# Graph network with an attention layer: row gathers of both directions as one GpSimd stream

## The chip, the cores and the metric

One core of one Trainium2 chip. The metric is the device time of one execution in microseconds (us); of several executions the median is taken. The engines are named as in the profile: PE (TensorE, matrix products; PEld is its weight load), DVE (VectorE), ACT (ScalarE), POOL (GpSimd), SP (SyncE, used here only to issue DMAs). SBUF is the on-chip memory of 128 partitions, PSUM the accumulators that PE writes.

## The reference, cut to what matters

Four graph layers run over the same 3125 nodes and 50000 edges, each as `x = x + layer(relu(layernorm(x)))`. The change lies in the fourth, an attention layer with 4 heads of 32 features, which runs twice, once with `(src, dst)` and once with `(dst, src)`:

```
def _attention_aggregate(h_proj, sender, receiver, attn_vec, num_nodes):
    h_sender = h_proj[sender]
    h_receiver = h_proj[receiver]
    e = einsum(h_sender, attn_vec[:, :HD]) + einsum(h_receiver, attn_vec[:, HD:])
    e = leaky_relu(e, 0.2)
    e_max = segment_max(e, receiver)
    alpha = exp(e - e_max[receiver])
    alpha_sum = segment_sum(alpha, receiver)
    alpha = alpha / (alpha_sum[receiver] + 1e-8)
    return segment_sum(h_sender * alpha[..., None], receiver)
```

The two results, `h @ W_self` and a bias are added, normalised and added to x.

## The kernel before, in words

The edges were sorted earlier in the kernel so that a chunk of 128 edges (one per partition) has all its receivers in one tile of 128 nodes. Direction d = 0 has CH[0] = 416 chunks, direction 1 has 448. Eight chunks are a group (`GROUP`), so there are GR = 52 and 56 groups, two groups are a step of 16 slots (`SLOTS`; ST = 26 and 28), four groups are a lap (LP = 13 and 14). `T_att[d]` is a table in DRAM with a row of 140 float32 values per node: 128 projected features and the sender score of the 4 heads, each split into three bfloat16 parts.

For each direction three stages follow one another; the loop `for d in range(2)` on PE, DVE and ACT sets this order.

**The top stage** (`top_pe`, `top_dve`, `top_act` or `late_top_act`) finds for each chunk and head the maximum of the senders' scores per receiver. For each chunk the sender rows are fetched by one indirect DMA on POOL, which reads 128 row numbers and brings 128 rows of 560 bytes. PE turns the scores of a group (`turn`: eight transposes, L1098 in direction 0, L1100 in direction 1), ACT copies them to `sT` (L1049, L1074), DVE makes the mask of a group (`others`, L1145, 1.2 us), PE adds mask and scores in PSUM (`mask`: one 512-column product L1112 and four of 128 columns L1116 per chunk, into one of four banks) and DVE takes the maximum over 512 columns (`reduce`, L1154). PE waits before a chunk until DVE has reduced the chunk that had the bank (`reduced`), and DVE waits for PE's chunk (`masked_ready`).

**The guard stage** (`guard_*`) combines the maxima over chunks, spreads them over the edges and takes the exponential. It starts with whole-array DVE operations (L1188 to L1200), then runs over groups.

**The weighted stage** (`weighted_*`) brings the features of each group back from DRAM into `ring2` (four groups deep), DVE builds a one-hot (L1381) and scales the features (L1387), ACT casts (L1397, L1398), PE sums into the nodes (L1411, L1415 by way of L534) and reports with `weighed`.

How rows are gathered differs by direction:

- Direction 0: `round_pool` (L866) gathers into the 16 slots of `G`, half of them per group. Before the eight gathers of a half it waits for `idx_ready`: ACT copies the row numbers of the half into `idxbuf` (`indices`, L1041), and for this ACT waits until PE is done with the half (`used`) and until the features of the half's previous group are written to DRAM (`spilled`). SP writes them out (`spill_sp`, L1305) from rows with a gap, so in 512-byte pieces. `turn` and `mask` of one group follow each other on PE.
- Direction 1: when the last gather of direction 0 is issued, POOL goes on by itself with `ahead_pool` (L1322) in a ring of three groups (`ring1`), while the other engines are still in direction 0. For each group POOL copies the row numbers into `idxbuf1` (L1318), issues eight gathers, then for the group before waits for its landing, casts its scores to `sE` (L1329) and issues the write of its features itself (`send`, L1332). The scores of a group come to PE out of `sE` by an ACT copy (L1068), and PE turns group n+1 before it masks group n.

`back_sp` on SP (L1361) loads the features of a group into `ring2` once the group four before it is `weighed`. The tables are written by SP (L1463 to L1465) before all this, first `T_att[0]`, then `T_att[1]`.

```
p.wait_ge(idx_ready, 2 * i + half + 1)                               # round_pool, direction 0
a.wait_ge(used[half], SB[d] + 1 + i); a.wait_ge(spilled[half], spills)  # indices, direction 0
p.wait_ge(spilled1[b], 16 * i)                                       # ahead_pool, direction 1
```

Of the kernel before, what the change touches and what calls it, by code (L numbers as in the profile page):

```python
# [14 lines left out]
P = 128  # L15
# [83 lines left out]
def gnn_kernel(nc, edges, x_in, consts, steps, weights, bias_cols, bias_rows, attn, out):  # L99
    with ExitStack() as ctx:  # L100
# [50 lines left out]
        idxbuf = sb("idxbuf", [P, 2, GROUP], I32)  # L151
        idxbuf1 = sb("idxbuf1", [P, RING1, GROUP], I32)
# [62 lines left out]
        G = view(18816, SLOTS * ROW_ATT).rearrange("p (s f) -> p s f", s=SLOTS)  # L215
# [5 lines left out]
        ring2 = big[:, 0:RING2 * GROUP * D].rearrange("p (b j f) -> p b j f", b=RING2, j=GROUP)  # L221
# [34 lines left out]
        spill = [dram(f"spill{d}", [P, CH[d] * D]) for d in range(2)]  # L256
# [32 lines left out]
        idx_ready = sem("idx_ready")  # L289
        landed = [sem(f"landed{i}") for i in range(SLOTS)]  # L290
# [3 lines left out]
        gathers_begun = sem("gathers_begun")  # L294
        scatters_begun = sem("scatters_begun")
        spills_begun = sem("spills_begun")
# [24 lines left out]
        idx_copied, scores_here, scores_brought = sem("idx_copied"), sem("scores_here"), sem("scores_brought")  # L321
# [7 lines left out]
        spilled = [sem(f"spilled{i}") for i in range(2)]  # L329
# [529 lines left out]
        def round_pool(p, table, slots):  # L859
            def step(i):  # L860
                for half in range(2):
                    p.wait_ge(idx_ready, 2 * i + half + 1)
                    p.sem_inc(gathers_begun)
                    for j in range(GROUP):
                        s = half * GROUP + j
                        p.indirect_dma_start(out=slots[s], out_offset=None, in_=table[:, :],  # L866
                                             in_offset=bass.IndirectOffsetOnAxis(ap=idxbuf[:, half, j:j + 1], axis=0)) \
                            .then_inc(landed[s], 16)

            with p.Fori(0, ST[0]) as i:  # L870
                step(i)

# [160 lines left out]

        def top_act(a, d):
            def indices(i, half, spills=None):
                c = bass.ds(i * SLOTS + half * GROUP, GROUP)
                a.wait_ge(used[half], SB[d] + 1 + i)
                if spills is not None:

                    a.wait_ge(spilled[half], spills)  # L1040
                a.copy(idxbuf[:, half, :], idx[:, d, c]).then_inc(idx_ready, 1)  # L1041

            def step(i, more):
                for half in range(2):
                    a.wait_ge(sT_summed, 2 * (SB[d] + i) + half + 1)
                    c = bass.ds(i * SLOTS + half * GROUP, GROUP)
                    a.copy(sE[0][:, c, :], G[:, half * GROUP:(half + 1) * GROUP, D:])
                    at = (4 + 2 * half) * BANK
                    a.copy(sT[0:SPLIT * HEADS, half * GROUP:(half + 1) * GROUP, :],  # L1049
                           PS[0:SPLIT * HEADS, at:at + GROUP * P].rearrange("p (j e) -> p j e", j=GROUP)) \  # L1050
                        .then_inc(sT_ready, 1)
                    if more:
                        indices(i + 1, half, 16 * (SB[d] + i + 1))

            for half in range(2):
                indices(0, half)
            a.wait_ge(table["att1"], 32)
            with a.Fori(0, ST[d] - 1) as i:
                step(i, True)
            step(ST[d] - 1, False)  # L1060

        def late_top_act(a, d):
# [763 lines left out]
```

## Time and profile before

| | us |
|---|---|
| median of 3 runs | 3891.18 (3883.42 to 3916.75) |
| the profiled execution, its own time | 3879.82 |
| its span (first to last instruction) | 3878.1 |
| around the span | 1.7 |
| POOL busy | 1674.5 (43%) |
| PE busy | 2448.0 (63%) |
| DVE busy | 2411.5 (62%) |
| ACT busy | 850.4 (22%) |

The span is what the rows below add up to. "Busy" is the time in which an engine executes; waits do not count. A timeline row gives the start in us from the span's start, the duration in us, engine, line, operation, what it writes and reads, how many instructions were merged into the row, and in brackets the idle time before it with what ended that.

### The profile page before, as it was taken

What the parts mean: (1) busy time and instruction counts of PE and PEld (TensorE: products, weight loads), DVE (VectorE), ACT (ScalarE), POOL (GpSimd) and SP (SyncE); (2) the same over time, 40 slices, a digit from 0 to 9 for tenths busy, and PEclk for the clock granted to TensorE, in tenths of its full rate; (3) what the DMA queues carried; (4) which work ended last, traced back from release to release, by engine and by line L of the source; (5) the groups of instructions that cost most, each with busy time, mean ns of one, the idle gap of its engine ahead of it and who ended that gap; (6) DMA issues with size and microseconds to landing.
All of it is one profiled execution on the core that took longest, in us unless ns stands there. A gap on an engine that the chain in (4) does not pass through costs nothing.

```text
span 3878.1 us, 55460 instructions
## 1 busy us (share of the span) xinstructions
PE 2448.0 (63%) x16100; PEld 1531.4 (39%) x16104; DVE 2411.5 (62%) x3408; ACT 850.4 (22%) x1443; POOL 1674.5 (43%) x1465
## 2 busy tenths in 40 slices
PE   0688777776598998563343443443766667675663
PEld 0333333333345555233232322221666444444663
DVE  8998777767622025772343444445865667689877
ACT  0397333310102001200000000000533111113442
POOL 6300000000017777887455455557777777740000
PEclk9799999998799999786676777765588788885697
DMA  1000111133242320450422222223266332250252
GB/s 61 0 0 9 46 50 47 47 119 136 74 138 61 99 57 1 86 103 1 86 80 72 75 71 76 71 77 66 77 199 203 89 84 80 82 58 0 76 162 81
DMA packets 241699, 290.84 MB, mean 75 GB/s; under 512 B 120540, under 2 KB 187066, under 8 KB 241514
## 3 DMA queue, kind: packets, MB, share of 16 engines
q1 hardware_dynamic: 193066, 197.84, 16.8%
q0 software_dynamic: 48576, 92.23, 11.0%
q8 instruction: 37, 0.61, 0.1%
q14 instruction: 20, 0.16, 0.0%
HBM read 186.34 MB, written 82.70 MB: 69 GB/s over the span
## 4 chain that ended last, share of the span: by engine, by line
PE 34%; DVE 17%; issue 16%; POOL 15%; another core or an unknown queue 10%; ACT 5%; DMA 1%; DVEq 1%; ACTq 1%; SPq 0%; PEld 0%; PEldq 0%; POOLq 0%
POOL order L1490 15%; PE PS L534 13%; PE PS L1116 6%; PE PS L1112 5%; PE PS L658 5%; ACT arena L510 3%; DVE arena L1154 3%; DVE arena L555 2%; DVE arena L1211 2%; PE PS L472 1%; ACT arena L1049 1%; PE PS L1257 1%; DVE arena L371 1%; DVE arena L1387 1%
## 5 line engine op out<-in xcount | busy, mean ns | idle before, releaser
L1490 POOL DMA_INDIRECT order<-arena x400 | 570.5, 1426 | 1121.8 <-issue 1121.8
L534 PE MATMUL PS<-arena 128*128 128x400 f16 (+2 forms) x4320 | 762.9, 332 | 268.0 <-issue 92.7
L1154 DVE TENSOR_REDUCE arena<-PS 128x512 f32 (+1 forms) x864 | 558.7, 688 | 588.0 <-remote 287.9
L1112 PE MATMUL PS<-big_id,arena 128*128 128x512 bf16 x864 | 407.3, 471 | 554.5 <-ACT arena L1049 269.0
L534 PEld LDWEIGHTS PS<-arena 128*128 128x128 f16 (+2 forms) x4320 | 472.5, 143 | 547.0 <-issue 344.1
L1322 POOL DMA_INDIRECT arena<-T_att,idxbuf x448 | 513.5, 1146 | 165.0 <-issue 121.1
L866 POOL DMA_INDIRECT arena<-T_att,idxbuf x416 | 393.8, 947 | 380.9 <-ACT idxbuf L1041 240.0
L1116 PE MATMUL PS<-arena,pick 128*128 128x128 bf16 x3456 | 405.1, 251 | 0.0
L1116 PEld LDWEIGHTS PS<-arena,pick 128*128 128x128 bf16 x3456 | 324.9, 115 | 151.3 <-issue 86.8
L658 PE MATMUL PS<-arena 128*128 128x512 f16 (+1 forms) x1575 | 316.3, 361 | 94.6 <-issue 81.9
L555 DVE TENSOR_SCALAR arena<-arena 128x1600 f16<-128x1600 f16 x448 | 269.6, 634 | 121.8 <-PE PS L534 112.5
L1112 PEld LDWEIGHTS PS<-big_id,arena 128*128 128x128 bf16 x864 | 96.7, 112 | 626.6 <-DVE arena L1154 465.1
L658 PEld LDWEIGHTS PS<-arena 128*128 128x128 bf16 x1575 | 147.4, 99 | 260.2 <-issue 106.7
L1381 DVE TENSOR_TENSOR arena<-cst,key 128x1024 f32<-128x1024 f32 x108 | 132.3, 1225 | 127.2 <-PE PS L534 92.4
L510 ACT ACTIVATE arena<-arena 125x128 f16<-125x128 f16 x600 | 186.1, 388 | 77.7 <-DVE arena L489 72.2
L746 DVE TENSOR_TENSOR arena<-arena 128x3200 f32<-128x3200 f32 x48 | 167.7, 3494 | 31.7 <-DMA arena<-A 31.3
L1257 PE MATMUL PS<-ident_b,arena 128*128 128x128 bf16 x864 | 111.1, 310 | 88.6 <-issue 67.0
L484 DVE TENSOR_SCALAR arena<-arena 125x448 f16<-125x448 f16 x400 | 160.2, 425 | 0.2 <-PE PS L534 0.2
L844 PE MATMUL PS<-arena 128*128 128x400 f16 x800 | 146.8, 337 | 10.8 <-DVE arena L821 8.8
L947 PE MATMUL PS<-arena,W 128*128 (+1 forms) x384 | 138.7, 521 | 21.0 <-DVE arena L977 9.5
L1291 ACT COPY arena<-PS 128x1024 bf16<-128x1024 bf16 x108 | 109.3, 1012 | 165.5 <-PE PS L1257 157.8
L1074 ACT COPY arena<-PS 12x1024 bf16<-12x1024 bf16 x56 | 56.1, 1001 | 405.3 <-PE PS L1100 219.0
(250 smaller groups left out, 3122.7 us busy)
## 6 DMA issues: line engine op xcount, KB each, us to landing
arena<-spill SPq DMA_DIRECT2D x108, 512.0 KB
arena<-A SPq DMA_DIRECT2D x50, 800.0 KB
spill<-arena POOLq DMA_DIRECT2D x56, 512.0 KB
spill<-arena SPq DMA_DIRECT2D x52, 512.0 KB
A<-arena SPq DMA_DIRECT2D x50, 400.0 KB, 2.3
arena<-A SPq DMA_DIRECT2D x50, 400.0 KB
arena<-T_att,idxbuf POOLq DMA_INDIRECT x864
order<-arena POOLq DMA_INDIRECT x400
```

The costliest lines, as they stand in the source:

```text
L484: v.tensor_scalar(A0[g][:, j, :], steps_h[0:EP, 0:CH[1]], sort_v[:, 0, c], None, ALU.is_equal)
L510: last = a.activation(B0[:, g, j, k, :], eq0[:, g, j, :], ACT.Copy, scale=sort_v[:, 2 + k, c])
L534: return t.matmul(where, lhsT, rhs, start=False, stop=True, skip_group_check=True)
L555: v.tensor_scalar(oh_d[s], steps_h, dst_in[:, bass.ds(RING_D * i + s, 1)], None, ALU.is_equal) \
L658: last = t.matmul(PS[:, a0:a1], narrow[s][:, k, :], strips[g % RING][:, a0:a1], start=(k == 0 and s == 0), stop=(k == TILES - 1 and s == S ...
L746: last = v.tensor_tensor(deg_sum, deg_sum, strips[g % RING], ALU.add)
L866: p.indirect_dma_start(out=slots[s], out_offset=None, in_=table[:, :], in_offset=bass.IndirectOffsetOnAxis(ap=idxbuf[:, half, j:j + 1], ax ...
L1112: t.matmul(PS[:, bank:bank + BANK], OHb[:, s, :], big_id[:, :].unsqueeze(1).to_broadcast([P, HEADS, P]), start=True, stop=False, skip_grou ...
L1116: last = t.matmul(PS[:, bank + hd * P:bank + (hd + 1) * P], pick[:, hd, :], sT[:, s, :], start=False, stop=True, skip_group_check=True)
L1154: v.tensor_reduce(cmax[d][:, :, bass.ds(i * SLOTS + half * GROUP + j, 1)].rearrange("p h k -> p (h k)"), PS[:, bank:bank + BANK].rearrange ...
L1322: p.indirect_dma_start(out=ring1[:, b, j, :], out_offset=None, in_=T_att[d][:, :], in_offset=bass.IndirectOffsetOnAxis(ap=idxbuf1[:, b, j: ...
L1490: p.indirect_dma_start(out=order0[:, :], out_offset=bass.IndirectOffsetOnAxis(ap=addr[:, j:j + 1], axis=0), in_=packed[:, j:j + 1], in_off ...
```

## The change

One stream `stream_pool` on POOL gathers all 108 groups of both directions into `ring1`, written out without a loop, with the row numbers read straight from `idx`. The gathers of group n are followed by the cast of the scores of group n-1 (`keep`; KEEPS is 1), and POOL waits until this cast is done before it goes on. Before group n it also waits until group n-3 is written out and cast. The stream starts when both tables are written and the order of direction 0 is there. SP writes every group out (`spill_sp`) as soon as it has landed, as whole rows of 140 values (4480 bytes per partition), to one array `spill`. Both directions use what was `late_top_act` and the direction-1 order of PE's `turn` and `mask`. `idxbuf`, `idxbuf1`, `G`'s slots, the 16 `landed` semaphores, `round_pool`, `ahead_pool` and `back_sp` go. The loads into `ring2` (rows of 140 instead of 128 values) are issued by ACT: three ahead of the loop, and the one for group n+3 behind the casts of group n.

```
 def top_act(a, d):                       # now for both directions
     def bring(i, half):
-        n = 2 * i + half
-        a.wait_ge(scores_here, n + 1)
-        a.wait_ge(sT_summed, 2 * SB[d] + n - 1)
+        n = GB[d] + 2 * i + half
+        a.wait_ge(scores_here, KEEPS * n + KEEPS)
+        a.wait_ge(sT_summed, n + 1)
         a.copy(score_buf[:, half, :, :], sE[d][...]).then_inc(scores_brought, 1)
...
 def top_pe(t, d):
-    if d == 0:
-        with t.Fori(0, ST[d]) as i:
-            for half in range(2):
-                turn(i, half)
-                mask(i, half)
+    turn(0, 0)
+    with t.Fori(0, ST[d] - 1) as i:
+        turn(i, 1)
+        mask(i, 0)
+        turn(i + 1, 0)
+        mask(i, 1)
...
+def stream_pool(p):
+    def gather(n, part):
+        d, b = int(n >= GR[0]), n % RING1
+        if n == 0 and part == 0:
+            p.wait_ge(order0_ready, 1)
+            for name in ("att0", "att1"):
+                p.wait_ge(table[name], 32)
+        if n >= RING1 and part == 0:
+            p.wait_ge(spilled1[b], 16 * (n // RING1))
+            p.wait_ge(scores_here, KEEPS * (n - RING1 + 1))
+        for j in range(part * GROUP // KEEPS, (part + 1) * GROUP // KEEPS):
+            k = (n - GB[d]) * GROUP + j
+            p.indirect_dma_start(out=ring1[:, b, j, :], out_offset=None, in_=T_att[d][:, :],
+                                 in_offset=bass.IndirectOffsetOnAxis(ap=idx[:, d, k:k + 1], axis=0)) \
+                .then_inc(landed1[b], 16)
+    def keep(n, part):
+        d, b = int(n >= GR[0]), n % RING1
+        g = (n - GB[d]) * GROUP + part * GROUP // KEEPS
+        w = GROUP // KEEPS
+        if part == 0:
+            p.wait_ge(landed1[b], 16 * GROUP * (n // RING1 + 1))
+        p.tensor_copy(sE[d][:, g:g + w, :], ring1[:, b, part * w:(part + 1) * w, D:]).then_inc(scores_here, 1)
+        p.wait_ge(scores_here, KEEPS * n + part + 1)
+    for n in range(ALL_GROUPS):
+        for part in range(KEEPS):
+            gather(n, part)
+            if n:
+                keep(n - 1, part)
+    for part in range(KEEPS):
+        keep(ALL_GROUPS - 1, part)
+def spill_sp(sp):
+    with sp.Fori(0, ALL_GROUPS // RING1) as i:
+        for b in range(RING1):
+            sp.wait_ge(landed1[b], 16 * GROUP * (i + 1))
+            c = bass.ds((i * RING1 + b) * (GROUP * ROW_ATT), GROUP * ROW_ATT)
+            sp.dma_start(spill[:, c], ring1[:, b, :, :].rearrange("p j f -> p (j f)")) \
+                .then_inc(spilled1[b], 16)
...
 def weighted_act(a, d):
+    for b in range(RING1):
+        a.wait_ge(spilled1[b], 16 * len(range(b, GB[d] + GR[d], RING1)))
+    def bring(i, b):
+        a.wait_ge(weighed, GB[d] + RING2 * i + b + 1)
+        c = bass.ds((GB[d] + i * RING2 + b) * (GROUP * ROW_ATT), GROUP * ROW_ATT)
+        a.dma_start(ring2[:, b, :, :].rearrange("p j f -> p (j f)"), spill[:, c]).then_inc(back[b], 16)
...
+    for b in range(RING2 - 1):
+        bring(0, b)
+    with a.Fori(0, LP[d] - 1) as i:
+        for b in range(RING2):
+            cast(i, b)
+            bring(i + 1 if b else i, (b - 1) % RING2)
```

## Rows read from the trace of the kernel before

**Rows 1.** Busy time of each engine by stage; first row: the columns.
```profile
core 0: us, PE busy (x) PEld busy (x) DVE busy (x) ACT busy (x) POOL busy (x), PEclk, DMA share, GB/s
...
1883.00:2669.00 786.00, 342.26 (x2484) 213.68 (x2485) 326.96 (x461) 70.90 (x154) 418.86 (x446) 0.69 0.30 76
2669.00:2814.00 145.00, 81.73 (x855) 71.05 (x854) 130.75 (x143) 55.50 (x54) 114.69 (x84) 0.51 0.25 73
2814.00:3018.00 204.00, 139.47 (x1254) 131.78 (x1253) 121.88 (x104) 76.92 (x106) 154.95 (x147) 0.85 0.62 195
...
3028.00:3499.00 471.00, 328.32 (x2688) 202.64 (x2686) 343.37 (x507) 65.26 (x110) 307.14 (x350) 0.82 0.34 75
...
3647.00:3831.00 184.00, 127.82 (x1350) 120.45 (x1349) 133.43 (x115) 83.96 (x113) 0.00 (x0) 0.99 0.46 149
```

**Rows 2.** Direction-0 gathers: ns min/median/max, first and last start; waits (us, times).
```profile
L866 POOL DMA_INDIRECT arena<-T_att,idxbuf x416: 938/944/1211, 1882.6 to 2632.8; - x139
...
  ACT idxbuf L1041: 240.0, 26
```

**Rows 3.** Timeline of POOL in direction 0, end of one burst of gathers and next.
```profile
2204.55 0.94 POOL L866 DMA_INDIRECT arena<-T_att,idxbuf  x1 [0.30 <-issue]
2215.26 0.94 POOL L866 DMA_INDIRECT arena<-T_att,idxbuf  x1 [9.76 <-ACT idxbuf L1041]
...
2234.67 0.94 POOL L866 DMA_INDIRECT arena<-T_att,idxbuf  x1 [0.31 <-issue]
```

**Rows 4.** Timeline of DVE around the burst of gathers that begins at 2215.26.
```profile
2218.24 1.29 DVE L1154 TENSOR_REDUCE arena<-PS 128x512 f32 x2 [0.68 <-PE PS L1116]
...
2228.24 0.69 DVE L1154 TENSOR_REDUCE arena<-PS 128x512 f32 x1 [2.49 <-remote]
2232.54 0.69 DVE L1154 TENSOR_REDUCE arena<-PS 128x512 f32 x1 [3.60 <-remote]
2238.22 1.29 DVE L1154 TENSOR_REDUCE arena<-PS 128x512 f32 x2 [4.99 <-remote]
```

**Rows 5.** Timeline of POOL in direction 1, between the gathers of two groups.
```profile
3111.93 0.28 POOL L1329 CAST W<-arena 128x96 f32 x1
3112.99 0.94 POOL L1332 DMA_DIRECT2D spill<-arena  x1 [0.78 <-POOL W L1329]
3113.93 0.21 POOL L1318 COPY idxbuf<-idx 128x8 int32 x1
3114.94 0.98 POOL L1322 DMA_INDIRECT arena<-T_att,idxbuf  x1 [0.81 <-POOL idxbuf L1318]
```

**Rows 6.** Direction-1 gathers (L1322) alone, by stage: length, POOL busy (count).
```profile
2669.00:2814.00 145.00, 97.39 (x61) 0.51 0.25 73
2814.00:3018.00 204.00, 127.26 (x107) 0.85 0.62 195
3040.00:3440.00 400.00, 244.62 (x240) 0.81 0.35 81
```

**Rows 7.** The chain in order of time: the second table's DMA, start and length.
```profile
1874.39 16.04 DMA T_att<-parts
```

**Rows 8.** DVE's reductions (L1154) alone, with and without gathers beside them.
```profile
3040.00:3440.00 400.00, 229.13 (x361) 0.81 0.35 81
3459.00:3499.00 40.00, 33.58 (x56) 1.00 0.04 14
```

**Rows 9.** Timelines of DVE and POOL: a mask beside a gather.
```profile
3236.47 1.22 DVE L1145 TENSOR_TENSOR arena<-cst,key 128x1024 bf16<-128x1024 f32 x1
...
3237.04 1.50 POOL L1322 DMA_INDIRECT arena<-T_att,idxbuf  x1 [0.81 <-POOL idxbuf L1318]
```

**Rows 10.** Timeline of POOL in the guard stage, a long gather.
```profile
2699.05 5.28 POOL L1322 DMA_INDIRECT arena<-T_att,idxbuf  x1 [0.30 <-issue]
```

**Rows 11.** Weighted stage: ACT's timeline in direction 1; SP's issues, ns min/median/max.
```profile
3705.36 0.63 ACT L1397 COPY exs<-arena 128x96 bf16 x1 [2.09 <-DVE arena L1381]
...
L1361 SPq DMA_DIRECT2D arena<-spill x108: 332/333/373, 2806.9 to 3816.8; - x108
```

More of the change, by code:

```diff
@@ L255, in gnn_kernel @@
         T_att = [dram(f"T_att{d}", [NP_, ROW_ATT]) for d in range(2)]
-        spill = [dram(f"spill{d}", [P, CH[d] * D]) for d in range(2)]
+        spill = dram("spill", [P, sum(CH) * ROW_ATT])
         dve_step, act_step, pool_step = sem("dve_step"), sem("act_step"), sem("pool_step")
@@ L1031, in chain_dve @@
                     elu_dve(v, 8 + 6 * i + 4 + X + 1, X, "fc2", agg2T[:, :, cols(i, X)], ("res2", 4 * i + 2 + X + 1))
+        KEEPS = 1
         def top_act(a, d):
[L1035 to L1062, printed above, removed]
             def bring(i, half):
-                n = 2 * i + half
-                a.wait_ge(scores_here, n + 1)
-                a.wait_ge(sT_summed, 2 * SB[d] + n - 1)
+                n = GB[d] + 2 * i + half
+                a.wait_ge(scores_here, KEEPS * n + KEEPS)
+                a.wait_ge(sT_summed, n + 1)
                 a.copy(score_buf[:, half, :, :], sE[d][:, bass.ds(i * SLOTS + half * GROUP, GROUP), :]) \
@@ L1119, in mask @@
                 t.nop().then_inc(used[half], 1)
-            if d == 0:
-                with t.Fori(0, ST[d]) as i:
-                    for half in range(2):
-                        turn(i, half)
-                        mask(i, half)
-            else:
-                turn(0, 0)
-                with t.Fori(0, ST[d] - 1) as i:
-                    turn(i, 1)
-                    mask(i, 0)
-                    turn(i + 1, 0)
-                    mask(i, 1)
-                turn(ST[d] - 1, 1)
-                mask(ST[d] - 1, 0)
-                mask(ST[d] - 1, 1)
+            turn(0, 0)
[4 more added lines that the diff above has]
+                mask(i, 1)
+            turn(ST[d] - 1, 1)
+            mask(ST[d] - 1, 0)
+            mask(ST[d] - 1, 1)
             for half in range(2):
@@ L1282, in guard_act @@
         def guard_act(a, d):
-            for half in range(2):
-                a.wait_ge(spilled[half], 16 * ST[0])
             with a.Fori(0, LP[d]) as i:
@@ L1310, in ahead_pool @@
-        def ahead_pool(p, d):
-            p.wait_ge(self_summed, 1)
-            def gather(i, b, first=False):
-                if not first:
-                    p.wait_ge(spilled1[b], 16 * i)
-                c = bass.ds((i * RING1 + b) * GROUP, GROUP)
-                p.tensor_copy(idxbuf1[:, b, :], idx[:, d, c]).then_inc(idx_copied, 1)
-                p.wait_ge(idx_copied, i * RING1 + b + 1)
-                p.sem_inc(gathers_begun)
-                for j in range(GROUP):
+        ALL_GROUPS = sum(GR)
@@ L1336, in ahead_pool @@
-            turns, odd = GR[d] // RING1, GR[d] % RING1
-            for b in range(RING1):
-                gather(0, b, True)
-                if b:
-                    send(0, b - 1)
-            with p.Fori(1, turns) as i:
-                for b in range(RING1):
-                    gather(i, b)
-                    send(i if b else i - 1, (b - 1) % RING1)
-            for b in range(odd):
-                gather(turns, b)
-                send(turns if b else turns - 1, (b - 1) % RING1)
-            send(turns - (odd == 0), (odd - 1) % RING1)
@@ L1465, in _ @@
                 sp.dma_start(rows[:, :, D:], parts[:, d, :, :]).then_inc(table[f"att{d}"], 16)
-            spill_sp(sp, 0)
-            for d in range(2):
-                back_sp(sp, d)
+            spill_sp(sp)
             sp.wait_ge(x_final, 1)
@@ L1494, in _ @@
             pool_link(p.memset(sT, 0.0))
-            p.wait_ge(table["att0"], 32)
-            round_pool(p, T_att[0], [G[:, s, :] for s in range(SLOTS)])
-            p.wait_ge(table["att1"], 32)
-            ahead_pool(p, 1)
+            p.wait_ge(self_summed, 1)
+            stream_pool(p)
         @block.vector
```

91 lines of the change are left out of this document (19 added, 72 removed).

## The prediction, made before the changed kernel ran

> **What bounds the kernel now.** The table by stage comes first [rows 1]. The attention layer takes 1948 us of the 3878.1: direction 0 has a top stage of 786 us (1883 to 2669), a guard stage of 145 and a weighted stage of 204, direction 1 has a top stage of 471, a guard stage of 148 (3499 to 3647) and a weighted stage of 184. In the first top stage no engine is full (POOL 419 of 786 us, PE 342, DVE 327), although direction 1 does more groups in 471. So a loop of waits bounds it. The view of the gathers' line names the loop [rows 2]: POOL stood 240 us, 26 times, waiting for ACT's copy of the row numbers, so once in a step of two groups. The timeline shows one such wait [rows 3]: the last gather of a burst ends at 2205.49, the next starts at 2215.26. The copy waits for PE, PE for DVE, and a period of two groups is 786/26 = 30.2 us, 15.1 us a group.
>
> There is a second thing to see, and it decides this change. Beside a burst of gathers DVE's reductions thin out [rows 4]: after 2218.24 and its neighbours they come at 2228.24, 2232.54 and only at 2238.22, about 4.3 us apart though each takes 0.69, and two come at once 2.6 us after the burst's last gather has ended (2234.67 + 0.94 = 2235.6 [rows 3]). In direction 1, where POOL makes a break of about 3 us between groups of eight gathers [rows 5], 361 reductions fit in 400 us, 8.9 us per group of eight; as soon as POOL is through, 56 fit in 40 us, 5.7 us per group [rows 8]. So gathers slow the consumers down, and breaks between them give the time back.
>
> **Part 1: the period of the stream.** A gather takes 0.944 us (the median) and 0.30 us pass before the next [rows 2, 3]. Eight make 8 x 0.944 + 7 x 0.30 = 9.65 us. Between two groups of direction 1 there are now the cast 0.28, a gap of 0.78, the issue of the write 0.94, the copy of the row numbers 0.21 and a gap of 0.81 [rows 5]: 3.02, together 12.7 us. The write goes to SP and the copy goes away; what stays is the cast and one gap behind its own semaphore, 0.28 + 0.8 = 1.08. That gives 10.7 us. To it comes what DVE does to gathers: the mask L1145, 1.22 us, overlaps a gather that took 1.50 [rows 9], and over the stage 240 gathers took 244.6 us, 1.02 each [rows 6], 0.6 us more per eight. The stream's period beside a top stage is 11.3 us. Bounds: 10.7 (no overlap) and 12.7 (the break does not shrink). A GpSimd instruction written out 864 times costs nothing extra in this sum; the 0.30 us gap is the same inside and outside loops as far as these rows go, and the upper bound covers it.
>
> The Trainium skill (GPSIMD Engine Reference, Key points) says that GpSimd shares its SBUF interfaces with VectorE and contends with instructions that have two SBUF inputs, which speaks against a denser stream; the trace agrees [rows 9]. By that rule alone, with the mask's full 1.22 us lost in each group, the period would be 11.9 us.
>
> **Part 2: top stage of direction 0.** The stream waits for both tables; the second has landed at 1874.4 + 16.0 = 1890.4 [rows 7], against 1882.6 for the first gather now [rows 2], so it starts 8 us later. The scores of group 51 are kept behind the gathers of group 52: 1890.5 + 53 x 11.3 = 2489.4. Then ACT's copy, PE's eight transposes, ACT's copy to sT and two groups of masks and reductions follow; I take 2 + 2 x 8 = 18 us from the pace of rows 8. The stage ends at about 2507, against 2669: **162 us less**. This holds while the consumers need less than 11.3 us a group. Their pace beside the new stream is the number that no row shows. In direction 1 a period of 13.3 us (400 us for 30 groups) holds 12.0 reductions; the change takes 1.9 us of quiet out of it, in which at the free pace of 0.71 us some 2.7 would have been made. So 9.3 in 11.4 us, 9.8 us a group; I take **10 us**. The lower bound is 5.7 (no gather beside). The upper one is the spacing in the burst of direction 0, 4.3 us per reduction, 34 us a group [rows 4]. I take the value near the direction-1 rows because there too POOL breaks behind every eight gathers; but the break kept is a third of the one there, and the burst of rows 4 had only a short halt in its middle.
>
> The Trainium skill (SBUF — State Buffer, Who interferes with whom) says that a VectorE tensor_reduce never contends on trn2 and that PE and ACT wait on nobody. Rows 8 do not agree: 8.9 against 5.7 us a group. What the time would be by that rule stands with the rivals.
>
> **Part 3: guard and weighted stage of direction 0.** 349 us now, already with a stream beside them [rows 1]. Their work is unchanged. The stream beside them is denser: direction 1's weighted stage without gathers takes 184/56 = 3.29 us a group, direction 0's 204/52 = 3.92, so 33 us are paid for the stream now; if it is 15% denser I count **6 us more**. The loads into ring2 move from SP to ACT, behind a wait for `weighed`; behind that wait stand ACT's casts of the next group. ACT stands idle 2.09 us before such a cast, and an issue takes SP 0.33 us [rows 11]. The load of group n+3 waits for group n-1, and the next cast needs a one-hot that DVE makes only after group n-1 too, so I take nothing; the bounds are 0 and 0.6 us a group, and a gain is excluded since SP had nothing else to do. A load grows from 4096 to 4480 bytes per partition, 9%; the DMA share is 0.62 and 0.46, so it stays hidden.
>
> **Part 4: the stream behind 2489.** 55 groups of direction 1 remain: 55 x 10.7 = 588 us, plus what gathers now lose in the guard stage (61 took 97.4 us, 39.8 over 0.944 each, one of them as long as 5.28 us [rows 6, 10]) and in the weighted one (107 took 127.3, 26.3 over), plus 0.6 for some 31 groups: 588 + 40 + 26 + 19 = 673. It ends at 3162.
>
> **Part 5: top stage of direction 1.** It starts at 2507 + 349 + 6 + 10 (the output step between the stages) = 2872 and never lacks rows: the stream is then some 26 groups ahead. For 290 us it runs beside the stream at 10 us a group, 29 groups; the other 27 at 5.7 make 154, and the last masks 5. The sum is 449; now it is 471: **22 us less**. The guard and weighted stages of direction 1 have no gathers beside them, before or after; nothing changes.
>
> **Sum**, against the profiled execution's own 3879.8 us (its span 3878.1 and 1.7 around it): -162 + 6 - 22 = -178, so 3879.8 - 178 = **3702 us**. The median of the three runs, 3891.2, is 11 us above that execution; the new median may lie above mine by as much, which the range covers. A measurement of this kernel tells about 1% (39 us) from no change.
>
> **The rivals.**
> - **The consumers starve (slower).** The 1.1 us break may be too short to give back what the gathers hold up: in rows 4 a release came 2.6 us after the last gather. Then POOL runs free, for it never waits for PE or DVE, only for its own casts and the writes, and the consumers crawl until it is through, at about 3150. With 22 us a group (2.6 us per reduction and the mask), the first top stage ends at 1914 + 52 x 22 = 3058, 389 later than now; guard and weighted stage then run almost without gathers, 33 less; the second top stage runs entirely free, 56 x 5.7 and some 20 at its two ends = 338, 133 less: 389 - 33 - 133 = +223, **4103 us**. It is slower than now from 17.5 us a group on. For it: rows 4. Against it: rows 8, which had the same eight gathers at a stretch.
> - **Halfway.** Every second break releases: 14.4 us a group. First top stage to 2663, 6 less than now; guard and weighted 6 more; second top stage 136 us at 14.4 (9.4 groups), then 46.6 at 5.7 and 10 at the ends: 411, 60 less: **3820 us**.
> - **The stream stays at 12.7 us** (fetching the long code, or the gap behind the cast grows): first top stage 53 x 1.4 = 74 us longer than forecast; the stream then ends 156 us later, near 3318, and the second top stage, at its present 8.9 us a group beside it, takes 458 us, 9 more: **3785 us**. This is also the case in which the change does not do what it says.
> - **ACT's waits delay the casts** by 0.6 us in each of 108 groups: 65 us on the forecast, **3767 us**. Against it the 2.09 us of idle time [rows 11].
> - **Reductions at 5.7 us beside gathers**: the second top stage takes 320 us instead of 449: **3573 us**. Against it rows 8. By the Trainium skill (SBUF — State Buffer, Who interferes with whom) this would be the case.
>
> **How the numbers follow.** Forecast 0.48, starving 0.16, halfway 0.16, longer stream 0.09, ACT 0.07, no contention 0.02, something near no change 0.02. The forecast's own range is 3660 to 3755 (period 10.7 to 11.9, consumers 8.9 to 11.5). The range that is to hold the time 8 times in 10 reaches to the halfway case and into the mild end of starving: 3655 to 3920. Faster by over 1%: 0.48 + 0.14 + 0.09 + 0.07 + 0.02 = 0.80, less 0.02 for cases that add up, 0.78. Within 1%: 0.06. Slower: 0.16.
>
> **What would show it.** In the new profile the wait of POOL for ACT's copy is gone; in the timeline, groups of gathers start 10.7 to 11.9 us apart; 416 gathers of direction 0 end near 2480 and all near 3160; the first top stage ends near 2507, DVE makes eight reductions in about 11 us there, and in the second top stage first about 10, then 5.7 us a group. ACT's idle time before L1397's copy stays above 1 us. I am wrong if reductions beside the stream come more than 2 us apart on average, or if the gathers of a group are over 12 us apart.

## The result and the profile after

The changed kernel takes **4382.32 us** (median of 10 runs, 4380.46 to 4389.48); the kernel before, run beside it, 3895.04 (10 runs, 3870.66 to 3916.75). The ratio is 1.1253, with a 95% interval of 1.1227 to 1.128: 12.5% slower. The forecast was 3702 us, faster, with a range up to 3920. It was wrong in sign, and the time lies outside the range. Ratios here and below are to the kernel before, run beside each kernel, and leave out runs over 1.5% above the fastest of their kernel, which of all runs shown are two of e2's four.

Read the profile of the changed kernel as that of before was read, by stage first. Its span is 4377.2 us against 3878.1, 499.1 more. The columns are those of [rows 1]:

```profile
1888.00:3370.00 1482.00, 326.39 (x2504) 178.81 (x2504) 336.81 (x486) 61.26 (x104) 855.00 (x972) 0.58 0.30 84
3370.00:3485.00 115.00, 73.57 (x832) 67.30 (x832) 105.09 (x119) 55.50 (x54) 0.00 (x0) 0.50 0.04 15
3485.00:3650.00 165.00, 116.42 (x1216) 109.94 (x1218) 122.17 (x105) 75.90 (x104) 0.00 (x0) 0.98 0.54 170
3666.00:3998.00 332.00, 299.60 (x2672) 168.56 (x2670) 331.19 (x507) 63.38 (x108) 0.00 (x0) 1.00 0.00 0
3998.00:4147.00 149.00, 84.81 (x907) 74.89 (x907) 137.69 (x144) 58.37 (x57) 0.00 (x0) 0.51 0.03 12
4147.00:4330.00 183.00, 127.09 (x1349) 120.33 (x1347) 132.44 (x115) 83.94 (x113) 0.00 (x0) 0.99 0.53 166
```

The first top stage takes 1482 us where it took 786, with the same work in it: PE 326 us busy against 342, DVE 337 against 327. POOL is busy for 855 us in that one stage and for none behind it, so the whole stream of both directions lies inside the first top stage. By the first and last reduction of each stage: the first top stage ends 674 us later than before (3347 for 2673), from there to the first reduction of direction 1 are 38 us less (319 for 357), the second top stage takes 137 less (331 for 468), and what follows it takes the same 380. 674 - 38 - 137 = 499: the whole difference.

How fast the consumers go beside the stream and behind it is seen from DVE's reductions alone (line L1094 answers to L1154 of [rows 8]; length, DVE busy and count, clock, DMA share, GB/s):

```profile
2400.00:3000.00 600.00, 27.74 (x40) 0.50 0.36 103
...
3200.00:3300.00 100.00, 82.44 (x137) 1.00 0.00 0
```

40 reductions in 600 us beside the stream, one in 15 us, 120 us a group. With the stream over, 137 in 100 us, 5.8 us a group. TensorE's granted clock is at 0.50 of 2.4 GHz, its lower level of 1.2 GHz, while it has next to nothing to run, and at the upper one afterwards. That is no cause: the products of a chunk take 1.03 us at the lower level (2507.49 to 2508.52 below) and 0.61 at the upper (3200.09 to 3200.70), and a chunk beside the stream takes 15.

The timelines show the same from near by. POOL, between two groups (its gaps are the counterpart of [rows 5]):

```profile
2498.11 0.95 POOL L1253 DMA_INDIRECT arena<-T_att,idx  x1 [0.30 <-issue]
2499.06 0.27 POOL L1263 CAST W<-arena 128x96 bf16<-128x96 f32 x1
2502.62 0.96 POOL L1253 DMA_INDIRECT arena<-T_att,idx  x1 [3.29 <-remote]
...
2511.39 0.95 POOL L1253 DMA_INDIRECT arena<-T_att,idx  x1 [0.30 <-issue]
2512.34 0.28 POOL L1263 CAST W<-arena 128x96 bf16<-128x96 f32 x1
2512.89 0.96 POOL L1253 DMA_INDIRECT arena<-T_att,idx  x1 [0.27 <-issue]
```

DVE at the same time, and then PE:

```profile
2506.74 0.69 DVE L1094 TENSOR_REDUCE arena<-PS 128x512 f32 x1 [9.14 <-issue]
2538.35 0.69 DVE L1094 TENSOR_REDUCE arena<-PS 128x512 f32 x1 [30.92 <-issue]
2551.64 0.69 DVE L1094 TENSOR_REDUCE arena<-PS 128x512 f32 x1 [12.60 <-remote]
```
```profile
2507.49 0.61 PE L1058 MATMUL PS<-big_id,arena 128*128 128x512 bf16 x1 [8.80 <-issue]
2507.89 0.63 PE L1062 MATMUL PS<-arena,pick 128*128 128x128 bf16 x4
2539.10 0.61 PE L1058 MATMUL PS<-big_id,arena 128*128 128x512 bf16 x1 [30.58 <-DVE arena L1094]
```

DVE waits 30.92 us for the next chunk, PE 30.58 us for DVE, and what either executes is over in one or two microseconds. No engine is busy; "issue" means that the profile shows nothing that was waited for.

The first four chunks show what is late. All four banks are free then, so PE needs nobody:

```profile
1919.88 0.60 PE L1058 MATMUL PS<-big_id,arena 128*128 128x512 bf16 x1
...
1922.83 0.63 PE L1062 MATMUL PS<-arena,pick 128*128 128x128 bf16 x4
```
```profile
1928.80 0.69 DVE L1094 TENSOR_REDUCE arena<-PS 128x512 f32 x1 [48.26 <-remote]
1943.51 0.69 DVE L1094 TENSOR_REDUCE arena<-PS 128x512 f32 x1 [14.02 <-remote]
1956.87 0.69 DVE L1094 TENSOR_REDUCE arena<-PS 128x512 f32 x1 [12.67 <-issue]
1970.16 0.69 DVE L1094 TENSOR_REDUCE arena<-PS 128x512 f32 x1 [12.60 <-remote]
```

PE's row of all four chunks is over at 1923.46; DVE begins their reductions 5.3, 20.1, 33.4 and 46.7 us after that. The other way nothing is late: PE starts the fifth chunk at 1929.55, 0.06 us after the first reduction (1928.80 + 0.69) has freed its bank. It is the same for all 66 reductions between 2000 and 3000 us: each begins 38 to 77 us (median 54) after the end that the trace gives for the chunk's last product, and PE starts the next chunk in that bank 0.06 us after it. Without gathers (3150 to 3340) the first distance is 0.9 to 2.2 us. So PE is not kept from starting; late is the end of its work or the word of it, by some 54 us for the four chunks under way. Which of the two, the trace does not tell, since it measures the starts of products and models their ends.

The break between two groups of gathers, 1.08 us in the forecast, is 0.55 (2512.89 - 2512.34), except where POOL hears late of its own cast: at 2502.62 it had stood 3.29 us. (The write of the group that had held the slot was over 19 us before, so it was not that wait.) With these the 51 breaks of direction 0 have a mean of 1.37 us.

### The profile page after: what moved, and what is told of

It is laid out like the page before. It is cut to its first block, busy times and chain, and to the rows that moved or that the text cites. A ratio compares the mean times of both kernels' runs of the same rounds, so it can differ in the third digit from the quotient of the medians.

```text
span 4377.2 us, 54605 instructions
## 1 busy us (share of the span) xinstructions
PE 2374.9 (54%) x16100; PEld 1440.7 (33%) x16104; DVE 2384.6 (54%) x3408; ACT 840.9 (19%) x1391; POOL 1526.7 (35%) x1405
## 4 chain that ended last, share of the span: by engine, by line
PE 30%; another core or an unknown queue 19%; issue 17%; DVE 15%; POOL 13%; ACT 4%; DVEq 1%; DMA 1%; ACTq 0%; SPq 0%; PEldq 0%; POOLq 0%
POOL order L1424 13%; PE PS L526 12%; PE PS L1058 6%; PE PS L650 5%; PE PS L1062 4%; ACT arena L502 3%; DVE arena L1151 2%; DVE arena L1094 2%; DVE arena L547 2%; PE PS L464 1%; DVE arena L363 1%; PE PS L1197 1%; DVE arena L478 1%; PE PS L912 0%
## 5 line engine op out<-in xcount | busy, mean ns | idle before, releaser
L1094 DVE TENSOR_REDUCE arena<-PS 128x512 f32 (+1 forms) x864 | 534.3, 694 | 1155.0 <-remote 838.3
L1058 PE MATMUL PS<-big_id,arena 128*128 128x512 bf16 x864 | 356.9, 413 | 1138.0 <-issue 575.3
L1253 POOL DMA_INDIRECT arena<-T_att,idx x864 | 824.9, 955 | 383.5 <-issue 257.6
L526 PE MATMUL PS<-arena 128*128 128x400 f16 (+2 forms) x4320 | 743.7, 326 | 261.3 <-issue 125.6
L526 PEld LDWEIGHTS PS<-arena 128*128 128x128 f16 (+2 forms) x4320 | 454.8, 137 | 541.1 <-issue 336.7
L1058 PEld LDWEIGHTS PS<-big_id,arena 128*128 128x128 bf16 x864 | 83.8, 97 | 1281.2 <-DVE arena L1094 689.4
L1026 ACT COPY arena<-PS 12x1024 bf16<-12x1024 bf16 x108 | 108.2, 1002 | 1606.9 <-remote 1040.4
L1062 PE MATMUL PS<-arena,pick 128*128 128x128 bf16 x3456 | 356.5, 229 | 0.0
L1062 PEld LDWEIGHTS PS<-arena,pick 128*128 128x128 bf16 x3456 | 282.2, 103 | 117.0 <-issue 25.6
L1323 ACT CAST arena<-arena 128x1024 bf16<-128x1024 f32 x108 | 140.2, 1299 | 0.0
```

The costliest lines, as they stand in the source:

```text
L526: return t.matmul(where, lhsT, rhs, start=False, stop=True, skip_group_check=True)
L1058: t.matmul(PS[:, bank:bank + BANK], OHb[:, s, :], big_id[:, :].unsqueeze(1).to_broadcast([P, HEADS, P]), start=True, stop=False, skip_grou ...
L1062: last = t.matmul(PS[:, bank + hd * P:bank + (hd + 1) * P], pick[:, hd, :], sT[:, s, :], start=False, stop=True, skip_group_check=True)
L1094: v.tensor_reduce(cmax[d][:, :, bass.ds(i * SLOTS + half * GROUP + j, 1)].rearrange("p h k -> p (h k)"), PS[:, bank:bank + BANK].rearrange ...
L1253: p.indirect_dma_start(out=ring1[:, b, j, :], out_offset=None, in_=T_att[d][:, :], in_offset=bass.IndirectOffsetOnAxis(ap=idx[:, d, k:k + ...
```

## The experiments

All are edits of the changed kernel. A time without a number of runs is that of one run. The count to compare is that of reductions between 2000 and 3000 us, 66 in the changed kernel; where the first top stage is over by then, between 2000 and 2400. What is called POOL's own break is the time from the end of a group's last gather to the next group's first when no signal is late, read from POOL's timeline.

**e1: one `sem_inc` ahead of each eight gathers.** The kernel before had one there (`gathers_begun`), and the change took it away with its gap of 0.8 us.

```
+                for _ in range(1):
+                    p.sem_inc(pauses)
                 for j in range(part * GROUP // KEEPS, (part + 1) * GROUP // KEEPS):
```

> One increment of an unused semaphore before every eight gathers, as the kernel before had it: the break between groups of gathers should grow from 0.55 us to about 1.1, the length that the prediction counted on. Theory A (the length of POOL's break decides how many signals of PE reach DVE and ACT): the first top stage, 1450 us in the changed kernel, is clearly shorter, 700 to 1200 us, and the time 3850 to 4250. Theory B (the traffic of the rows decides): no change, 4370 to 4400. Theory C (the number of breaks decides, not their length): no change either.

Measured 4386.43 us. The break is now the 1.09 us that the forecast had assumed, as POOL's timeline shows:

```profile
2199.28 0.28 POOL L1266 CAST h<-arena 128x96 bf16<-128x96 f32 x1
2200.37 0.96 POOL L1256 DMA_INDIRECT arena<-T_att,idx  x1 [0.81 <-issue]
```

There are 72 reductions where 66 were. So the missing half microsecond is not what failed: with POOL's own break as forecast the consumers starve all the same.

**e2: five of them.**

```
-                for _ in range(1):
+                for _ in range(5):
```

> Five such increments: a break of about 3 us, as in direction 1 of the kernel before, and a period of 12.7 to 13 us. Theory A: reductions come at 8.5 to 10 us a group beside the stream, the first top stage takes 690 to 720 us, the time is 3770 to 3840, faster than both kernels. Theory B: the same bytes a fifth more slowly, the consumers still starve, 4300 us or more. Theory C: 4370 us or more, plus 0.

Measured 4193.63 us (median of 4 runs, 4142.77 to 4208.91); the ratio to before, from the two runs 4142.77 and 4179.93, is 1.0728 (1.0646 to 1.0809). The rows here are of the run of 4208.91. The break is 1.41 us, and there are four times the reductions of e1:

```profile
2000.00:3000.00 1000.00, 192.61 (x284) 0.54 0.36 100
```

A third of a microsecond more per group takes some 200 us off the program. The length of the break counts, though this is still slower than before.

**e4: two gathers at a stretch** (`KEEPS = 4`: the cast is done in four parts, each behind two gathers).

```
-        KEEPS = 1
+        KEEPS = 4
```

> KEEPS = 4: a short break (cast and 0.27 us) behind every two gathers instead of every eight, four times as many breaks. Theory A: a short break lets hardly anything through, 4300 us or more (up to 4500, as the stream gets longer). Theory C: signals pass four times as often, one per 3.5 us instead of one per 14 us, the first top stage takes below 1250 us and the time is below 4200.

Measured 4322.82 us, 127 reductions. There are four breaks in a group, but of 0.49 us each. More quiet in sum than in e2 (1.96 us against 1.41), and less than half the reductions. So the sum of the quiet does not decide by itself. But eight gathers and their gaps still take 11.17 us here, as in the changed kernel, and 11.29 in e2; the run does not tell whether the quiet must come in one piece or the stream must be slower than 11.17.

**e5: narrow rows.** The stream fetches the 48 bytes of scores from a table of their own instead of the row of 560; the features are not fetched.

```
-    p.indirect_dma_start(out=ring1[:, b, j, :], out_offset=None, in_=T_att[d][:, :],
+    p.indirect_dma_start(out=ring1[:, b, j, D:], out_offset=None, in_=T_narrow[d][:, :],
```

> The gathers fetch only the 12 scores of a row (48 bytes instead of 560) from a narrow table; the features are not fetched, so the weighted stages work on other data. Same number of gathers, same row numbers, a twelfth of the bytes. Theory A: nothing changes in the first top stage, 1400 to 1500 us, the time stays at 4350 to 4390. Theory B: the consumers no longer starve, 3600 to 3800 us.

Measured 4384.06 us, 67 reductions, though the mean rate of all DMAs in the stretch falls from 102 to 55 GB/s:

```profile
2000.00:3000.00 1000.00, 46.43 (x67) 0.50 0.20 55
```

The bytes that the gathers bring do not matter. The number of rows per gather, 128, was not varied.

**e7, e8, e12, e13: longer breaks**, by 12, 25, 8 and again 12 `sem_inc`.

> Twelve increments before every eight gathers. By the two runs before, the first costs 0.54 us and each further one 0.08, so the break is 2.0 us. Theory A (length of the break; reductions per 1000 us beside the stream so far: 67 at 0.55 us, 72 at 1.1, 284 at 1.4): 500 to 800 per 1000 us, time 3850 to 4050. If it is not the length but something in these instructions, the number stays at 284 and the time at 4200.

> Twenty-five increments: a break of about 3.0 us, the length that direction 1 of the kernel before had, period 12.7 to 13.2 us. Theory A: 850 to 950 reductions per 1000 us (direction 1 of the kernel before: 90 in 100 us), first top stage 690 to 720 us, time 3770 to 3850, faster than the kernel before. Otherwise the break alone is not what made direction 1 quick, and the write issued by POOL had a part: over 3950 us.

> Eight increments: a break of 1.6 us, between 1.4 (346 reductions of the first direction beside the whole stream, 4194 us) and 2.0 (the consumers keep pace, 3755 us). Theory A with a steep edge: either near 3740 to 3800 (edge below 1.6) or 3850 to 4100 (edge above).

> The kernel with twelve increments again, timed: 3740 to 3775, ratio to the kernel before 0.96 to 0.975, better than the one with twenty-five.

e7 took 3755.26 us. The edit and nothing else turns a 12.5% loss into a gain; in four runs, as e13, it is **3757.94 us** (3732.56 to 3779.61), ratio 0.9694 (0.9641 to 0.9747), faster than both kernels. e12 (8) took 3803.96, e8 (25) 3803.35 (4 runs, 3795.24 to 3818.4; ratio 0.9801, 0.9756 to 0.9846, a gain of about 2%). POOL's break in e13 is 1.95 us:

```profile
2201.58 0.27 POOL L1266 CAST h<-arena 128x96 bf16<-128x96 f32 x1
2203.53 0.97 POOL L1256 DMA_INDIRECT arena<-T_att,idx  x1 [1.68 <-issue]
```

and the reductions come beside the gathers as well as in the break; DVE's timeline:

```profile
2201.61 0.69 DVE L1095 TENSOR_REDUCE arena<-PS 128x512 f32 x1 [2.13 <-remote]
2204.56 0.69 DVE L1095 TENSOR_REDUCE arena<-PS 128x512 f32 x1 [2.26 <-PE PS L1063]
2205.42 0.69 DVE L1095 TENSOR_REDUCE arena<-PS 128x512 f32 x1 [0.16 <-PE PS L1063]
2206.27 0.69 DVE L1095 TENSOR_REDUCE arena<-PS 128x512 f32 x1 [0.16 <-issue]
```

Its stages, for [rows 1]:

```profile
1894.00:2541.00 647.00, 343.63 (x2496) 231.30 (x2496) 334.22 (x466) 61.17 (x104) 435.46 (x484) 0.71 0.35 95
...
2915.00:3351.00 436.00, 321.47 (x2667) 194.25 (x2665) 339.69 (x503) 63.06 (x106) 252.28 (x262) 0.86 0.33 78
```

The first top stage takes 647 us, 139 less than before, and the second 436, 35 less. This is the picture that the forecast drew for the change itself.

In the first top stage the stream sets the pace, so its eight reductions per period are a ceiling. How fast the consumers can go is seen in the second, where rows are in store. DVE's reductions there, in e12 and then in e13:

```profile
2940.00:3230.00 290.00, 125.19 (x193) 0.70 0.39 95
```
```profile
2940.00:3230.00 290.00, 175.34 (x276) 0.83 0.31 91
```

That is 12.0 us a group in e12 and 8.4 in e13 (9.2 in e7, the same kernel; 8.8 in e10; 7.8 in e8). With a break of 1.65 us the consumers are still held up in part.

**e10: the break filled with work.** A `memset` of 1.70 us on POOL in the break, which POOL waits for.

```
                 p.wait_ge(scores_here, KEEPS * n + part + 1)
+                p.memset(spare[:, :], 0.0).then_inc(spare_done, 1)
+                p.wait_ge(spare_done, KEEPS * n + part + 1)
```

> Behind the cast of every group POOL fills an unused tile (about 1.7 us) and waits for it: a break of 2.4 to 2.6 us in which POOL works nearly all the time but issues no gather. If a break between gathers is enough, whatever POOL does in it: 600 to 900 reductions per 1000 us, time 3800 to 4000. If POOL has to be idle: below 150 per 1000 us, time over 4300.

Measured 3774.31 us.

```profile
2200.33 1.70 POOL L1267 MEMSET spare<- 128x1920 bf16 x1
2202.30 0.97 POOL L1255 DMA_INDIRECT arena<-T_att,idx  x1 [0.27 <-POOL spare L1267]
```

POOL writes SBUF in the break, and the consumers keep pace: 258 reductions in 400 us, eight in each period of 12.42 us. So it is the absence of gathers that they need, not an idle POOL. (The period is longer as well.)

**e14: the quiet in two pieces**, six `sem_inc` ahead of every four gathers.

```
+                    if j % 4 == 0:
+                        for _ in range(6):
+                            p.sem_inc(pauses)
```

> Six increments before every four gathers: two breaks of about 1.2 and 1.5 us per group instead of one of 2.0, more quiet time in all, each break shorter. If the length of the single break decides: starved in part, 3900 to 4200. If the share of quiet time decides, or that a burst is no longer than four gathers: 3740 to 3790.

Measured 4186.49 us, 348 reductions. But POOL's timeline shows no second break: the gap ahead of the fifth gather stays at 0.30 us, and only the one ahead of the first has grown, to 1.21 behind the cast. A `sem_inc` is hidden under the gather that runs, until POOL has to wait for the cast. This run is therefore one more length of the single break, 1.49 us, and says nothing about two.

**e16: a `sem_inc` ahead of each gather**, meant to lengthen the 0.30 us gaps.

```
+                    p.sem_inc(pauses)
                     k = (n - GB[d]) * GROUP + j
```

> One increment before every gather: each gap between gathers 0.8 us instead of 0.30, gathers 1.75 us apart, no long break. If one PE instruction passes per gather whatever the gap: 1000 / (12 x 1.75) = 48 reductions per 1000 us, less than now, and the time is over 4700. If the gap decides how many pass: over 130 per 1000 us.

Measured 4371.5 us, 78 reductions. For the same reason it lengthened none of them (they stand at 0.30 in its timeline), and it is e1 over again. Whether a longer gap between single gathers would help stays open.

**e9, e11, e15: what is late on PE's side.** e9 tells DVE of the chunks in pairs, so there is one signal for two. e11 makes one of a chunk's four pick products (the scores of three heads are left out of the maximum). e15 makes each of them twice.

```
-                    last.then_inc(masked_ready, 1)
+                    if j % 2:
+                        last.then_inc(masked_ready, 2)
```
```
-                    for hd in range(HEADS):
+                    for hd in range(1):
```
```
+                        for _ in range(2):
                             last = t.matmul(PS[:, bank + hd * P:bank + (hd + 1) * P], pick[:, hd, :], sT[:, s, :],
```

> The stream of the changed kernel with its 0.55 us break; PE tells DVE of two chunks at a time (one signal worth two, behind the second chunk) and DVE waits once for both. The work is the same. If signals of PE are what comes through once per some 14 us: two reductions per signal, 120 to 150 per 1000 us instead of 67, first top stage some 100 to 150 us shorter. If PE's products themselves are held up: still 60 to 75 per 1000 us, time 4380.

> The changed kernel with its 0.55 us break; of the four products per chunk that add the scores of a head only the one of head 0 is left, so PE does two products per chunk instead of five (maxima of the other heads are those of the mask alone). The run with pairs kept 66 reductions per 1000 us although it needed half the signals. If what creeps beside the gathers is PE's own stream of weight loads and products: 66 x 5 / 2, so 120 to 170 reductions per 1000 us, time 4250 to 4330. If it is a delay of a chunk's result as a whole, whatever is in it: 60 to 75, time 4370 to 4390.

> Every product with pick twice, nine products per chunk instead of five (the maxima are of mask plus twice the score). The rule to test: beside the stream PE gets through one instruction (a weight load or a product) per gather, 1.25 us. Counted with the transpose of the chunk: 12 instructions per chunk in the changed kernel are 15.1 us, 66 reductions per 1000 us; 6 with two products are 7.5 us, 133 per 1000. Here it is 20: 25 us per chunk, 40 reductions per 1000 us. If the pace is bound by signals or by whole chunks instead: 55 to 70.

Measured 4380.84, 4316.93 and 4410.98 us, with, in this order:

```profile
2000.00:3000.00 1000.00, 42.58 (x66) 0.50 0.36 102
```
```profile
2000.00:3000.00 1000.00, 92.15 (x133) 0.50 0.36 102
```
```profile
2000.00:3000.00 1000.00, 27.70 (x40) 0.50 0.34 101
```

Half the signals change nothing. The number of PE's instructions changes the rate in inverse proportion. A chunk costs PE one weight load and one product for the mask, for each pick product, and for its transpose: 12 instructions in the changed kernel, 6 in e11, 20 in e15. 66 x 12 = 792, 133 x 6 = 798, 40 x 20 = 800 in 1000 us: each time the work of one PE instruction is passed on in 1.25 us on average, whatever it computes. (Weight loads and products come in pairs, so one pair in 2.5 us says the same.) The gathers of a group start 1.25 us apart too (0.945 + 0.30), but with the breaks there are 710 of them in these 1000 us, one in 1.41. So it is not one instruction per gather, and no run varied the distance of gathers; the like numbers may be chance.

In the changed kernel PE starts the instructions of a chunk together. In e15, where the chunks of the four banks are 72 loads and products, it comes to a stop itself:

```profile
2505.85 0.59 PE L1058 MATMUL PS<-big_id,arena 128*128 128x512 bf16 x1 [1.83 <-issue]
2509.35 0.27 PE L1063 MATMUL PS<-arena,pick 128*128 128x128 bf16 x1 [2.91 <-issue]
2510.76 0.27 PE L1063 MATMUL PS<-arena,pick 128*128 128x128 bf16 x1 [1.14 <-issue]
2512.86 0.27 PE L1063 MATMUL PS<-arena,pick 128*128 128x128 bf16 x1 [1.83 <-issue]
```

Between 2496 and 2549 us the products start 1.4 to 3.5 us apart, within a chunk too, where there is no bank to wait for. A full queue of instructions that have been started and are not yet reported as done would look like this; that is a reading, and nothing here shows such a queue.

**The lengths side by side.** The period is the mean from one group of gathers to the next in direction 0; reductions per period are the count times the period.

| kernel | POOL's own break (us) | period (us) | reductions per period | time (us) |
|---|---|---|---|---|
| changed | 0.55 | 11.15 | 0.7 | 4382.32 |
| e4, four breaks | 0.49 | 11.17 | 1.4 | 4322.82 |
| e1 | 1.09 | 11.14 | 0.8 | 4386.43 |
| e2 | 1.41 | 11.29 | 3.2 | 4193.63 |
| e14 | 1.49 | 11.44 | 4.0 | 4186.49 |
| e12 | 1.65 | 11.87 | 7.9 | 3803.96 |
| e7 | 1.96 | 12.02 | 7.9 | 3755.26 |
| e10 | 2.31 | 12.42 | 8.0 | 3774.31 |
| e8 | 3.0 | 13.12 | 8.0 | 3803.35 |

Eight reductions per period is keeping pace with the stream. Between a break of 1.41 and one of 1.65 us the rate goes from 3.2 to 7.9. Behind that a longer break costs period in the first top stage: 1.1 us more of it in each of 52 groups (e8 against e7) is 57 us of stream in direction 0, and e8's first top stage indeed ends 53 us later (2599 for 2546). Part of it comes back behind: to the first reduction of direction 1 e8 needs 24 us less (354 for 378), in the second top stage 11 more (460 for 449); 53 - 24 + 11 = 40, the whole difference of the two profiled runs. e12 ends its first top stage 15 us ahead of e7 (2531) and loses 29 and 35 us in the same two stretches (407 and 484). These are single profiled runs, and the four runs of e13 lie 47 us apart, so of the times behind 1.65 us only e8 against e13 (45 us, four runs each, without overlap) is clear.

Break and period grow together from e2 on. Eight gathers, seven gaps and the own break add up to 10.2 us in the changed kernel, 10.7 in e1 and in e4, 11.1 in e2 and in e14 and 11.3 in e12. So these runs fit two accounts alike: a break must be long enough, or the stream must by itself be slower than the 11.1 us below which no kernel here gets. The runs that could have parted them (e14, e16) did not lengthen the gaps between single gathers.

## Why the prediction was wrong, point by point

- **What bounds the kernel, and what the trace warned of: right.** Both observations held: the loop of waits is gone, and beside gathers the reductions thin out. The second decided, as the text said it would. So did its sign of being wrong, reductions more than 2 us apart beside the stream: they are 15 apart.
- **Part 1, the period: the sum right, two terms wrong.** Measured 11.15 us against 11.3. But the 0.8 us gap that it kept behind the cast does not belong to the cast. The gap [rows 5] stood there with a write, a copy or a semaphore instruction in it; the changed kernel's own break is 0.28 + 0.27 = 0.55. And no DVE work lengthened the gathers, for there was hardly any. What fills most of the rest up to 11.15 are breaks in which POOL hears late of its own cast, like the 3.29 us above. The eight kernels with a break of their own of 1.1 us or less all have periods between 11.1 and 11.2 (in e1 a sum of 10.7 us, in the changed kernel one of 10.2). POOL too is held there. That 11.15 lies near 11.3 is therefore luck.
- **Part 2, the consumers' pace of 10 us a group: this is the step that failed.** Measured 15 us per reduction, 120 us a group, 12 times the value taken and 3.5 times the upper bound of 34. The pace was taken from direction 1, where the break was 3 us, and scaled down by the reductions that would have been made in the 1.9 us that go. That assumes that a break returns time in proportion to its length. The runs show a steep rise in its place: from 1.65 us on all eight reductions of the first top stage are made in the period, at 1.41 they are 3.2, at 1.09 less than one. [rows 8] lay above that rise and the change below it, so a scaling in proportion could not reach it. The bound fell short (its own rows give 4.3 and 5.7 us between reductions, and 34 us took the smaller), it seems, because [rows 4] show a burst that has a quiet of several microseconds ahead and behind; an unbroken stream had no row.
- **Part 3: right.** The weighted stages with the loads on ACT take 165/52 = 3.17 and 183/56 = 3.27 us a group, where direction 1 took 184/56 = 3.29 before; neither ACT's waits nor the 4480 bytes cost anything. The 6 us for a denser stream beside them have no object, since the stream is over by then.
- **Part 4: near.** The stream starts at 1888 (forecast 1890.4), starts the last gather of direction 0 at 2466 (ends near 2480) and the last of all at 3094 (3162); it is shorter by the long gathers of guard and weighted stage, which it no longer meets.
- **Part 5: did not come to be tested**, as the second top stage runs wholly free: 332 us, which the starving case had put at 338. In e13, where the stream lies beside it, it takes 436, against a forecast of 449.
- **The rival "the consumers starve" is what happened**, with the right cause and the right sequence: POOL waits for nobody, the crawl lasts until the stream is through, the rest is shorter. It gave 4103 us and was 279 too low, for it took 22 us a group. With 120 us a group 10 groups are done beside 1206 us of stream (1888 to 3094); the other 42 at 5.8 make 244; 3094 + 244 = 3338 against 3347 measured. It had 0.16 because [rows 4] spoke for it and [rows 8] against it, but [rows 8] had a break three times as long. The text itself had named this objection ("the break kept is a third of the one there").
- **By the Trainium skill** (SBUF — State Buffer, Who interferes with whom) no DMA contends with a compute engine and PE waits on nobody. The runs do not show that freedom: 66 chunks against some 1370 in 1000 us (137 in 100), at the same instructions, beside gathers and without them. They do not show a contention at SBUF either: a reduction takes 0.69 us in both cases and PE starts 0.06 us after its bank is free; what is late is the end of PE's work or the word of it, of which the section does not speak.

That the consumers starve for want of a break of 1.65 us or more between groups is shown by e1, e2, e12, e7 and e10, which add nothing but such a break (and with it period; see above). That bytes, the count of signals and POOL's idleness do not decide is shown by e5, e9 and e10. That the work of PE is passed on at one instruction in 1.25 us is shown as a mean rate by three kernels, not as a mechanism. What holds it up stays open. One reading fits part of it: the packets of a gather end 2.17 us after its start in the trace (median), 1.23 us after the instruction's end, so a break below 1.23 us leaves no moment without a gather in work, and one of 1.41, 1.49 or 1.65 us leaves 0.18, 0.26 or 0.42. Against it stands that the late signals of the changed kernel stretch many breaks beyond 1.6 us (27 of 93 between 1950 and 3000 us) and that fewer than one reduction followed each. Such a break seems to be part of the hold-up and not a rest from it; this was not tried.

## What to carry to other kernels

A wait that an engine spends between bursts may be what lets the others run: before it is removed, look in the trace for the rate of the others during bursts and during pauses, and treat a rate that was only seen with long pauses as unknown for short ones. When a stream of small indirect gathers runs beside matrix work, measure its break length as a parameter: here 0.9 us more per eight gathers (1.09 to 1.96) is the difference between 13% slower (e1, one run, 4386.43 to 3876.93) and 3% faster. A producer that waits for nobody downstream should be given such a limit by design, since here nothing else stopped it from starving its consumers. And where two engines both stand idle, compare the start of the waiting one with the end of what it waits for: here that distance (54 us where it is 1 to 2 without gathers) names the late signal, which neither busy times nor the releasers in brackets do.

## What the runs showed of the hardware that was not expected

- Beside a stream of eight indirect gathers in 11.1 us, DVE gets the work of PE at a mean rate of one PE instruction (weight load or product) in 1.25 us, be the chunk of 6, 12 or 20 instructions; with 12 it is the same for rows of 48 and of 560 bytes.
- The hold-up goes one way. DVE starts 38 to 77 us after the trace's end of PE's last product of a chunk, PE 0.06 us after DVE's reduction. SP issues the write of a group 1.6 to 2 us after the end of its last gather in 98 of 108 groups, so the word of DMAs that have landed is mostly not held up.
- POOL is held as well: eight gathers of 0.945 us take a mean of no less than 11.1 us in any variant of the changed kernel, though 10.2 would do by the rows of its timeline without a late signal.
- A `sem_inc` behind a running gather costs POOL no time; the first behind the wait for a cast costs 0.54 us (0.81 for 0.27), and each of the next some 0.08 (1.13 with five, 1.37 with eight, 1.68 with twelve).
